# A four-layer graph network on one core: where VectorE does the last two operations of the graph behind

## The edit

`finish(i - 1)` is called between the weights of visit 4 and those of visit 5, and no longer after those of visit 5. Nothing else differs.

```diff
                     weights(i, s, 4)
                     if ends and nxt:
                         next(middle)
+                    if prev:
+                        finish(i - 1, 1 - s)
                     weights(i, s, 5)
                     if ends and not nxt:
                         next(middle)
-                    if prev:
-                        finish(i - 1, 1 - s)
```

## The computation

```python
h = einsum('bnd,ade->bane', feat_in, W)          # 12 heads of 32
th = tanh(h)
attn = leaky_relu(th @ w_src + (th @ w_dst).T)   # 512 x 512 for each head
attn = softmax(where(adj, attn, -999.0), -1)
feat_out = elu(attn @ h + b)
gate = sigmoid(feat_in @ H_w.T + H_b)
out = gate * feat_out + (1 - gate) * feat_in     # and x = x + out
```

## The kernel as it stood

| | |
|---|---|
| median of 3 runs | 3203.76 us |
| profiled execution, its own time | 3203.76 us |
| its span in the trace | 3202.0 us |
| PE busy | 3120.8 us (97%) |
| DVE busy | 2656.1 us (83%) |
| ACT busy | 1696.9 us (53%) |
| POOL busy | 1672.5 us (52%) |
| granted PE clock in 40 slices | 9 tenths or more in all |

### Its profile

How to read it: one execution, slowest core, us unless ns; L and a number is a source line. 1 busy time by engine, 2 the same in 40 slices (tenths; PEclk the granted TensorE clock), 3 DMA queues, 4 the chain that set the end, 5 groups by cost and what they waited for, 6 DMA issues and landing times. The chain is left out here.

```text
span 3202.0 us, 54279 instructions
## 1 busy us (share of the span) xinstructions
PE 3120.8 (97%) x18528; PEld 1548.5 (48%) x18528; DVE 2656.1 (83%) x5102; ACT 1696.9 (53%) x3155; POOL 1672.5 (52%) x919
## 2 busy tenths in 40 slices
PE   7999999998999999999999999999999999999996
PEld 3444444434555555655555444444444444444442
DVE  5899999997676777767776689999999999999998
ACT  3444545446666666666666344445444454544443
POOL 3566666663333333333333356666666666666665
PEclk9999999999999999999999999999999999999999
DMA  3233233341111111111112133233324323333331
GB/s 122 110 133 132 103 127 126 115 148 43 34 34 54 46 34 34 35 65 34 34 34 93 67 123 132 110 124 122 125 112 150 133 107 128 124 115 122 132 116 70
DMA packets 117813, 304.11 MB, mean 95 GB/s; under 512 B 7008, under 2 KB 91360, under 8 KB 99232
## 3 DMA queue, kind: packets, MB, share of 16 engines
q1 hardware_dynamic: 116064, 299.43, 25.3%
q10 hardware_dynamic: 1600, 2.80, 0.2%
HBM read 250.70 MB, written 51.51 MB: 94 GB/s over the span
## 5 line engine op out<-in xcount | busy, mean ns | idle before, releaser
L1231 DVE SCALAR_TENSOR_TENSOR wts<-vb,ucol,bank 128x512 f32<-128x512 f32 x2304 | 1528.4, 738 | 101.1 <-PE bank L596 91.8
L563 PE MATMUL bank<-wcat,hnT 128*128 128x384 f32 x2304 | 800.6, 494 | 2.3 <-ACT hnT L869 1.7
L593 PE MATMUL bank<-wts,negm 128*32 128x512 f32 x4608 | 672.8, 596 | 16.8 <-DVE wts L1231 16.8
L596 PE MATMUL bank<-wts,negm 128*3 128x512 f32 x4608 | 668.1, 592 | 0.0
L1598 POOL TENSOR_SCALAR hn<-zb,rinv 128x512 f32<-128x512 f32 x384 | 265.4, 692 | 650.1 <-DVE rinv L1376 379.0
L563 PEld LDWEIGHTS bank<-wcat,hnT 128*128 128x128 f32 x2304 | 420.4, 190 | 366.9 <-issue 83.3
L1508 POOL TENSOR_TENSOR o<-o,rcp 128x1536 f32<-128x1536 f32 x46 | 127.9, 2780 | 485.1 <-ACT o L909 485.1
L1384 DVE COPY wts<-bank 128x512 f32<-128x512 f32 x384 | 261.4, 681 | 122.6 <-PE bank L757 119.7
L1082 ACT ACTIVATE zb<-accT,nmax 128x512 f32<-128x512 f32 x384 | 276.2, 719 | 131.6 <-DVE nmax L1368 128.8
L873 ACT ACTIVATE hb<-bank 128x384 f32<-128x384 f32 x192 | 94.2, 490 | 430.8 <-PE bank L563 430.8
L1368 DVE CUSTOM_DVE_ANT_0 accT<-bank,negm 128x512 f32<-128x512 f32 x384 | 263.2, 685 | 66.3 <-PE bank L748 64.3
(11 more groups left out here) (101 smaller groups left out, 4195.6 us busy)
## 6 DMA issues: line engine op xcount, KB each, us to landing
vb<-vd SPq DMA_DIRECT2D x144, 1024.0 KB, 6.3
out<-res SPq DMA_DIRECT2D x64, 768.0 KB, 3.6
xin<-out SPq DMA_DIRECT2D x48, 768.0 KB, 4.6
maskb<-adj_t SPq DMA_DIRECT2D x48, 512.0 KB, 7.0
res<-out SPq DMA_DIRECT2D x16, 768.0 KB, 4.6
xin<-x SPq DMA_DIRECT2D x14, 768.0 KB, 4.6
maskb<-adj SPq DMA_DIRECT2D x16, 256.0 KB, 7.0
vd<-vrow SPq DMA_DIRECT2D x144, 8.0 KB
```

Source lines behind the costliest of these rows:

```text
L563: last = nc.tensor.matmul(bank[:, 0:D], hnT[:, c, n * P:(n + 1) * P], wcat[:, c, cols], start=c == 0, stop=c == KC - 1)
L593: nc.tensor.matmul(acc[32 * q:32 * q + 32, :], vals[:, s, t, Q * g + q, :], wts[:, v % 2, tt, q, :], start=t == 0, stop=t == NT - 1, tile_ ...
L596: last = nc.tensor.matmul(den[32 * q:32 * q + GROUPS, :], dden[:, s, t, Q * g + q, 2 - g:5 - g], wts[:, v % 2, tt, q, :], start=g == 0 and ...
L1231: last = nc.vector.scalar_tensor_tensor(out=wts[:, v % 2, tt, q, :], in0=vb[:, Q * g + q, :], scalar=ucol[:, s, t, Q * g + q:Q * g + q + 1 ...
```

## A guess before measuring

It took TensorE to bound steady graphs, unchanged, and VectorE the last graph of each stretch. Two drains of 3.54 us added to 3203.76 us gave 3210.8 us, with a range of 3206.5 to 3213.5.

## On the chip

The edit cost 6.2% of the run time.

The changed kernel takes 3400.76 us (median of 4 runs, 3398.69 to 3402.62), against 3203.55 us of the kernel before in the same comparison: a ratio of 1.0616, with a 95% interval of 1.0603 to 1.0628. It is 197 us slower. Its profiled execution has a span of 3399.5 us.

A forecast was written before the change was run, and what follows sets the result against it.

The forecast's parts named there:

- TensorE sets the pace of a steady graph, with VectorE a little ahead.: Steady GAT graphs: TensorE is the limit; VectorE stands idle 1.44 us after finishing, until TensorE has done visit 4.
- Finishing takes 3.54 us in its new place, so the weights of visit 5 come 1.1 us early and steady graphs do not change.: Steady graphs: finishing runs from about 335.75 to 339.3, visit 5's weights end at about 344.6, TensorE needs them at about 345.7.
- The last graph of each stretch pays, for VectorE is the limit there.: Ends of first and last GAT layers: finishing pushes visit 5 and the drain by 3.54 us each.
- The opening of the attention layer might absorb its delay.: MHA opening: earlier result lets GpSimd mask sooner; only the last drain pays, about 3207.3 us; chance of the same 0.40.

## Review

### Why the prediction was wrong

A graph's attention is six visits: in each, VectorE makes weights and TensorE multiplies with them. Of the 48 graphs, 44 are steady, with a graph before and one behind. The main cause of the 197 us: in its new place `finish` lies beside two instructions of GpSimd, the sum of the skip path and the product `values` for the next graph, and VectorE's two operations, each of which reads two SBUF tiles, take turns with them. It lasts 7.3 us and not 3.5 (the first operation 3.15 for 1.75 us beside the skip sum, the second 4.22 for 1.76 beside `values`), so the weights of visit 5 come about 2.5 us behind visit 4 in the steady graphs, and TensorE, which sets the pace, waits; after the wait its clock falls. With `values` held back until `finish` was done, all else as in the changed kernel, the time fell to 3234.4 us; with VectorE's old order and only `values` moved beside `finish`, it rose from 3202.8 to 3243.8 us.

Shares of the loss, estimated by differences of measured ratios: with `finish` moved in the two drains alone (the last graph of each of the two stretches of graph-attention layers) the kernel took 0.6% more (about 19 us); with TensorE kept at work by idle matmuls in the wait of the changed kernel, in 42 of the 44 steady graphs, it took 4.33% more, so that the wait in the steady graphs is 3.7% (about 119 us, 2.7 us for each of 44); the rest up to 6.16%, about 59 us, is the lower clock after the wait. The pages of the profile bear this out: from the kernel before to the changed one TensorE's waits for weights grow from 16.8 to 135.6 us and its busy time, longer at the lower clock, from 3120.8 to 3197.5, together 195.5 us, drains included.

- **TensorE sets the pace of a steady graph, with VectorE a little ahead.** That held for the kernel before. In the changed kernel VectorE's room is used up, and TensorE waits for it.
- **Finishing takes 3.54 us in its new place, so the weights of visit 5 come 1.1 us early and steady graphs do not change.** This is the step that failed. The 3.54 us were read where no instruction of GpSimd runs beside `finish`: in the kernel before, GpSimd has nothing to do at that time but wait for it. In the new place it measured 7.3 us, and the weights came 2.5 us late. The timeline of GpSimd in the kernel before shows it at work at the new place of `finish` and waiting at the old one:

```profile
333.79 3.46 POOL L1520 TENSOR_TENSOR skip<-skip,hn 128x1536 f32<-128x1536 f32 x1
...
337.22 2.77 POOL L1495 TENSOR_TENSOR negm<-hb,dcol 128x1536 f32<-128x1536 f32 x1
...
344.70 3.48 POOL L1525 TENSOR_TENSOR res<-ex,skip 128x1536 f32<-128x1536 f32 x1 [4.72 <-DVE ex L1267]
```

  The forecast put `finish` at 335.75 to 339.3, and these rows show that GpSimd works without a break from 333.79 to 339.99. An estimate from them, with the turns that the changed kernel showed: the first operation waits to 337.25 and ends at 339.0, `values` then runs to 341.8, the second operation to 343.5, and the weights of visit 5 end at 348.8, 3.1 us after visit 4 at 345.7, where 2.5 us were measured. The rows of before thus hold the wait, for a reader who knows of the turns. The Trainium skill has the rule that the two contend, in "SBUF — State Buffer", section "Who interferes with whom": "A DVE instruction with two SBUF inputs contends with a GpSimd instruction that reads SBUF". The trace agrees: 7.3 us beside GpSimd, 3.5 without it. By the same section of the Trainium skill an instruction of VectorE with at most one SBUF input, outside its two-port modes, does not contend. Here too the trace agrees: eight of the weights, whose mask lies in PSUM, take 5.34 us with GpSimd at work throughout (at 445.37 in the changed kernel) and 5.35 us with GpSimd idle (at 3166.64 in the kernel with only the drains moved).
- **The clock.** The sum had no term for it, since it had no wait. After a wait of 2.54 us the granted clock of visit 5 was 0.67 in the graph looked at, between the levels of 1.2 and 2.4 GHz, and about 59 us hang on it in all.
- **The last graph of each stretch pays, for VectorE is the limit there.** The direction held, the size did not: 2 x 3.54 us were forecast and about 19 us measured. In the last drain the same turns, here with the skip sum, make `finish` 6.8 us, and visit 5, after 8.5 us of waiting, runs slow: its first eight matmuls take 1.93 us and not 1.06.
- **The opening of the attention layer might absorb its delay.** It did not. With the drains alone moved, the time from visit 4 in the last graph of the first graph-attention layer to the fourth group of 16 matmuls of L769, well inside the masked attention layer behind it, is 130.5 us (719.35 to 849.87), and 120.1 before (719.90 to 840.03): 10.4 us more, none of it absorbed. The end of the program, from the start of visit 4 on, takes 36.4 us, and 27.6 before.

### What to carry to other kernels

Before an operation of VectorE that reads two SBUF tiles is moved, look at what GpSimd does in the new place: here its duration in the old one held only where GpSimd was idle. A slack of 1.1 us on the engine that feeds the busiest one was too small where two of its instructions could each stand behind one of about 3 us. When a wait appears on TensorE in every round, add what the clock may take after it; a run with idle matmuls in the wait measures that share.

### What the runs showed of the hardware

The turns are whole instructions, and they alternate. This is worked out from starts and durations in the changed kernel; no view shows the standing itself. An instruction of VectorE with two SBUF inputs that begins beside one of GpSimd stands for the rest of it, and the one of GpSimd is not slowed (the skip sum takes 3.45 us, 3.46 before); then GpSimd's next stands for VectorE's, though GpSimd had no gap (4.29 us for a 2.77 us product), and VectorE's next for that one (4.22 us for a 1.76 us operation). The section "Who interferes with whom" of the Trainium skill says of VectorE's two-port modes that whoever issues first has the shared ports for the whole instruction and the other fully blocks. The operations here, with two SBUF inputs, behave like it by the durations just given. Of the clock, a wait of about 2.5 us was not always followed by a fall: at 322.28 in the changed kernel, TensorE waited 2.43 us and the next eight matmuls took 1.06 us, at 463.36 it waited 2.54 us and they took 1.66. A wait of 0.60 us, in the kernel with the old order and only `values` moved, was followed by 1.06 us. What decides between the two was not tried.
